# Decoder layers on eight cores: the first weights on another queue, matmuls on zeros at the start, queries ahead of keys, fillers in the first score groups

## The diff under test

Two loads (query weights of 256 KB, key and value weights of 512 KB) are issued by ScalarE at the start of its program instead of SyncE. VectorE first clears the bf16 tiles for identity and mask; TensorE then runs 14 matmuls on them (128 x 512 columns, into bank 7) before the first projection. TensorE projects queries of tiles 0 and 1, then keys of 0 and 1, then queries of tile 2, all ahead of the first scores; VectorE's transposes follow that order, and the casts of identity and mask come before the transposes of the keys. In the first three score groups one such bf16 matmul into bank 7 follows each pair of heads (six in all).

```diff
--- before.py
+++ after.py
@@ -48,6 +48,7 @@
 SCORE_ORDER = (2, 3, 0, 1)
 Q_BANK = (0, 1, 3, 3)
 FILLERS = 1
+WARM = 14
 SCALE_A = float(2 * D) ** -0.5
 SCALE_X = float(DH) ** -0.5
 GONE = -3e38
@@ -125,7 +126,7 @@
                   "g_p": 1, "ln2_ep": 1, "ln2_rs": 1},
 }
 HALF_DMAS = "x_in xt_in".split()
-SEMS = """w_c w_c2 w_bc w_aq w_akv w_rows w_rows2 w_o w_b w_d ctx_in pen_in f0_in pen cast setup a_pad a_one a_bias dve_own0 dve_own1 dve_owna
+SEMS = """warm w_c w_c2 w_bc w_aq w_akv w_rows w_rows2 w_o w_b w_d ctx_in pen_in f0_in pen cast setup a_pad a_one a_bias dve_own0 dve_own1 dve_owna
 a_tq a_tkv a_qr a_kr a_q2 a_kt a_k2 a_vt a_v a_s a_mx a_nt a_qm a_st a_ex a_keep a_pv a_ot a_sa a_sp a_sat
 c_tp c_ct c_k c_v c_kb0 c_kc c_kb1 c_vb
 d_s d_mx d_ex d_vn d_out ln3_ag ln3_ep ln3_rs ln3_done dve_own
@@ -294,10 +295,8 @@
                     sp.dma_start(XT[h][:], xt[:, h * HALF:(h + 1) * HALF].rearrange("(k p) s -> p k s", p=P))\
                         .then_inc(group[h]["xt_in"], 16)
                     if h == 0:
-                        load_weights("a_q", "a_kv", "w_aq")
                         sp.dma_start(BC[:, :], cols).then_inc(s["w_bc"], 16)
                         sp.dma_start(K[:, 0:K_FIRST], consts[:, 0:K_FIRST]).then_inc(s["w_c"], 16)
-                        load_weights("a_kv", "x0_k", "w_akv")
                 sp.dma_start(K[:, K_FIRST:], consts[:, K_FIRST:]).then_inc(s["w_c2"], 16)
                 early = RO["x0_v"][1]
                 for h in range(2):
@@ -431,12 +430,14 @@
                             mm(bank[n % RING][:, :], identb[:], causalb[:].unsqueeze(1).to_broadcast([P, 4, P]),
                                start=True, stop=True)
 
-                def scores(group_):
+                def scores(group_, between=None):
                     for j in (0, 2):
                         for i in SCORE_ORDER[j:j + 2]:
                             score(group_, i)
                         for i in SCORE_ORDER[j:j + 2]:
                             hide_later(group_, i)
+                        if between:
+                            between(1)
                         if group_ == NJ:
                             fill(HPT * group_ + j + 2)
 
@@ -649,16 +650,24 @@
                     last.then_inc(g["d_v"], 1)
 
 
+                def keep_on(n):
+
+                    for _ in range(n):
+                        mm(bank[7][:, :], identb[:], causalb[:].unsqueeze(1).to_broadcast([P, 4, P]), start=True, stop=True)
+
+                pe.wait_ge(s["warm"], 2)
+                keep_on(WARM)
                 for t in range(2):
                     project_queries(t)
+                for t in range(2):
                     project_keys(t)
+                project_queries(2)
                 values(0)
-                scores(0)
-                project_queries(2)
-                scores(1)
+                scores(0, keep_on)
+                scores(1, keep_on)
                 project_keys(2)
                 values(1)
-                scores(2)
+                scores(2, keep_on)
                 project_queries(3)
                 project_keys(3)
                 scores(3)
@@ -912,6 +921,9 @@
                         A(qT[h][:, blk, :], m_[0][:, blk * HALF:(blk + 1) * HALF], ACT.Identity,
                           bias=col("d_q")[:, blk:blk + 1], scale=1.0 / D).then_inc(g["d_q"], 1)
 
+                for name, end, done in (("a_q", "a_kv", "w_aq"), ("a_kv", "x0_k", "w_akv")):
+                    cols_ = slice(WO[name][0], WO[end][0])
+                    act.dma_start(W[:, cols_], weights[:, cols_]).then_inc(s[done], 16)
                 act.wait_ge(s["a_pad"], 5)
                 A(first[:], nm[0][:, 0:1], ACT.Exp)
                 act.wait_ge(s["w_c"], 16)
@@ -1404,6 +1416,8 @@
                     V.tensor_tensor(v_d[h][:], m_[2][:, :].rearrange("p (t d) -> p t d", t=HN),
                                     row("d_v").unsqueeze(1).to_broadcast([P, HN, D]), ALU.add).then_inc(g["d_va"], 1)
 
+                v.memset(identb[:], 0.0).then_inc(s["warm"], 1)
+                v.memset(causalb[:], 0.0).then_inc(s["warm"], 1)
                 for t in (0, 1, 3):
                     v.memset(bank[t][:, :].rearrange("p (c e) -> p c e", e=2 * DH)[:, :, DH:2 * DH], 0.0).then_inc(s["a_pad"], 1)
                 for n in range(2):
@@ -1413,13 +1427,13 @@
                 v.memset(qw[:], 0.0).then_inc(s["setup"], 1)
                 for t in range(2):
                     turn_queries(t)
+                v.wait_ge(s["w_c"], 16)
+                V.tensor_copy(identb[:], ident).then_inc(s["cast"], 1)
+                V.tensor_copy(causalb[:], const("later")).then_inc(s["cast"], 1)
+                for t in range(2):
                     turn_keys(t)
-                    if t == 0:
-                        v.wait_ge(s["w_c"], 16)
-                        V.tensor_copy(identb[:], ident).then_inc(s["cast"], 1)
-                        V.tensor_copy(causalb[:], const("later")).then_inc(s["cast"], 1)
+                turn_queries(2)
                 maxima(0)
-                turn_queries(2)
                 maxima(1)
                 turn_keys(2)
                 maxima(2)
```

## What the kernel has to compute

```python
x = inputs @ W_qkv + b_qkv
x = x.reshape(Bv, HEADS, Sv, -1)          # 4, 16, 512, 48
q, k, v = jnp.split(x, 3, axis=-1)
qk = jnp.einsum('bhse,bhte->bhst', q, k) * scale
attn = jax.nn.softmax(qk + causal_mask, axis=-1)
sa = jnp.einsum('bhst,bhte->bhse', attn, v).reshape(Bv, Sv, -1)
return sa @ W_out + b_out
# then, with a layernorm after each residual sum:
# cross-attention to the context, a mixture of 8 experts (2 chosen) with a shared one,
# attention over the batch's tokens, windowed cross-attention with rotary positions,
# a second mixture of 8 gated experts with a shared one
```

## Baseline

| | us |
|---|---|
| median of 3 runs (lowest to highest) | 357.28 (353.63 to 357.5) |
| time of the profiled execution | 354.96 |
| its span on the slowest core | 353.4 |
| spans of the 8 cores | 344.2 to 353.4 |
| TensorE busy, slowest core | 304.3 (86%) |
| VectorE / ScalarE / GpSimd busy | 219.8 / 129.5 / 96.3 |
| first attention's projections and first scores | up to about 40 |

### Profiler output for the unedited kernel

How to read it: one execution, slowest core, us unless ns; L and a number is a source line. 1 busy time by engine, 2 the same in 40 slices (tenths; PEclk the granted TensorE clock), 3 DMA queues, 4 the chain that set the end, 5 groups by cost and what they waited for, 6 DMA issues and landing times.

```text
span 353.4 us, 6444 instructions; the slowest of 8 cores (344.2 to 353.4 us)
## 1 busy us (share of the span) xinstructions
PE 304.3 (86%) x1799; PEld 213.8 (60%) x1799; DVE 219.8 (62%) x536; ACT 129.5 (37%) x313; POOL 96.3 (27%) x112
## 2 busy tenths in 40 slices
PE   2799899999999598857989898986799889999981
PEld 1354423444436455846778577843399789999981
DVE  2446424555423779556677742443449999999993
ACT  1011133434252134406543210501146466666650
POOL 3433111112332210023220110051135455555521
PEclk9969858999999999988999989999989999999997
DMA  6998000000000000000000070004016446665200
GB/s 145 319 277 297 12 0 3 0 3 2 1 2 0 0 3 0 1 2 0 1 2 0 1 211 0 0 0 135 0 46 174 141 135 181 180 172 158 75 17 30
DMA packets 13970, 24.09 MB, mean 68 GB/s; under 512 B 2088, under 2 KB 8304, under 8 KB 13552
## 3 DMA queue, kind: packets, MB, share of 16 engines
q1 hardware_dynamic: 13936, 23.68, 22.8%
HBM read 23.41 MB, written 0.26 MB: 67 GB/s over the span
## 4 chain that ended last, share of the span: by engine, by line
PE 63%; DVE 16%; issue 11%; ACT 4%; DMA 2%; POOL 1%; DVEq 1%; SPq 0%; POOLq 0%; ACTq 0%
PE bank L462 6%; PE bank L773 6%; PE bank L334 6%; PE bank L416 6%; PE bank L774 5%; PE bank L775 5%; PE bank L471 3%; PE bank L615 3%; PE bank L339 3%; PE bank L395 3%; PE bank L424 2%; PE bank L707 2%; DMA W<-in_weights 2%; PE bank L431 2%; DVE stats L1097 2%
## 5 line engine op out<-in xcount | busy, mean ns | idle before, releaser
L1080 POOL TENSOR_TENSOR w13l<-fbuf,w13h 128x512 fp32r<-128x512 f32 x36 | 46.9, 1306 | 41.3 <-ACT w13h L943 40.0
L1201 DVE TENSOR_REDUCE nm<-bank 128x1 f32<-128x128 f32 (+3 forms) x64 | 28.4, 486 | 32.5 <-PE bank L424 32.4
L773 PE MATMUL bank<-XTh,w13h 128*128 128x256 f32 x144 | 41.5, 288 | 1.8 <-DVE XTl L1515 1.8
L774 PE MATMUL bank<-XTh,w13l 128*128 128x256 f32 x144 | 41.3, 287 | 0.0
L775 PE MATMUL bank<-XTl,w13h 128*128 128x256 f32 x144 | 41.2, 286 | 0.0
L416 PE MATMUL bank<-r_a 32*128 32x128 f32 (+3 forms) x128 | 37.7, 530 | 1.0 <-DVE nm L1201 0.5
L462 PE MATMUL bank<-r_a 32*128 32x512 f32 (+3 forms) x128 | 32.5, 528 | 0.7 <-ACT r_d L829 0.7
L1569 DVE TENSOR_TENSOR w2l<-fbuf,w2h 128x256 fp32r<-128x256 f32 x36 | 29.1, 807 | 1.1 <-ACT w2h L949 0.3
L773 PEld LDWEIGHTS bank<-XTh,w13h 128*128 128x128 f32 x144 | 28.1, 195 | 2.0 <-issue 2.0
L775 PEld LDWEIGHTS bank<-XTl,w13h 128*128 128x128 f32 x144 | 28.2, 196 | 0.0
L774 PEld LDWEIGHTS bank<-XTh,w13l 128*128 128x128 f32 x144 | 28.2, 196 | 0.0
(11 more groups left out here) (219 smaller groups left out, 608.2 us busy)
## 6 DMA issues: line engine op xcount, KB each, us to landing
fbuf<-in_experts SPq DMA_DIRECT2D x36, 256.0 KB, 3.1
fbuf<-in_experts SPq DMA_DIRECT2D x36, 128.0 KB, 2.8
fbuf<-in_f SPq DMA_DIRECT2D x1, 2304.0 KB
W<-in_weights SPq DMA_DIRECT2D x1, 1544.0 KB, 20.8
W<-in_weights SPq DMA_DIRECT2D x1, 1280.0 KB, 11.3
W<-in_weights SPq DMA_DIRECT2D x1, 776.0 KB, 13.2
BR<-in_rows SPq DMA_DIRECT2D x1, 516.0 KB, 18.6
XT<-in_xt SPq DMA_DIRECT2D x2, 256.0 KB, 5.9
```

Of the source, the lines that this page charges most:

```text
L773: mm(dst, lh, rh, start=start, stop=False, skip_group_check=True)
L774: mm(dst, ll, rh, start=False, stop=False, skip_group_check=True)
L1080: pool.tensor_tensor(w13l[:, c % N13], raw13[:, c % NR], w13h[:, c % N13].bitcast(F32), ALU.subtract)\
L1201: V.tensor_reduce(nm[t % 2][:, at_:at_ + 1], bank[n % RING][:, 0:cols], AX.X, ALU.max)\
```

## Measured

Slower: a run takes 4.3% more time than it did.

The changed kernel took 371.76 us (median of 6 executions, 369.34 to 374.61) against 354.81 us before (353.63 to 357.5): ratio 1.043, 95% interval 1.037 to 1.049. It is slower, where I had forecast 353.2 us, faster.

The account below looks back on a forecast made before the run. TensorE was taken to bound the kernel, first waiting for weights, then running without pause through the score groups. 357.3 - 3.1 (start) - 1.5 (clock) + 0.8 (fillers) = 353.5, shaded to 353.2 us; range 348.0 to 357.5.

Parts of the forecast that it names:

- The step that failed: Clock over the whole kernel: only the first dip's removal counted, a gain of 1.5 us; dips near 41 us and beyond left out.
- The step on the start: Before the first scores: full-speed first key projection, earlier key weights and third tile's queries taken ahead together save about 3.1 us.
- the term that I had for them: First key projection: matmuls on zeros ahead of it give it the second one's pace, saving 1.9 us on the path.
- my 0.5 to 1.5: Start: sending the key weights from ScalarE's queue issues them earlier, estimated at 0.5 to 1.5 us.
- The step on the fillers: Score groups: six added matmuls cost 0.1 to 0.2 us each on the path, about 0.8 us, partly overlapping waits for maxima.
- The step on the early dip: Core 0's clock of 0.57 from 20 to 25 us: busier first microseconds remove this dip, gaining 1.5 us, at most 2.4.
- the forecast of a gain over 1%: Whole kernel: faster by over 1%, given a chance of 0.55.
- The rival that I named: Fillers at full busy time, later x half and key weights, clock dips only moving later: about 361 us; slower, chance 0.07.

## Afterwards

### Why the prediction was wrong

**The main cause of the measured 4.3%.** Pairs of cores fell to a third level of TensorE's clock, 0.81 of full speed, at 12 to 15 us and stayed at it, with stretches at 0.50 in between, until about 174 to 180 us. Every one of the six executions had one to three pairs with such a low mean clock. Those cores averaged 367.4 us at a mean clock of 0.862, the others of the same executions 350.1 us at 0.944; the slowest core sets the time. In the traced execution the low cores had 127 us at 0.81 and 53 us at half speed, the two others none and 41 us, so about four fifths of the clock that they lost beyond the others is the 0.81 level. Between two cores of that execution that differ in this, 13.1 of 17.9 us were lost between the second transpose of the row maxima, at 55 to 58 us, and the second layer's experts, in stages that the change leaves as they were.

**The step that failed.** The sum had one term for the clock, a gain of 1.5 us from removing the first dip; whatever came later was put at nothing, as dips that "can move with the earlier start in either direction". The 0.81 level was neither in the sum nor among the rivals, and the cores that held it ended some 17 us later than the others (367.4 against 350.1).

**What brings the level, and what holds it.** The runs answer the first question in part. A variant of the changed kernel with ten more float32 matmuls on real data behind the first five projections had all eight cores at 0.81 from 14.2 to 16.1 us on, in its traced execution; the unaltered changed kernel had six cores in the first result, two of eight in one later trace and none in another; the kernel before had none. So a longer dense start brings it on more cores, in one traced execution each. The fillers are not needed: without them two cores fell at 14.2 and 14.4 us, and in the first result the clock of the slowest core fell before its first filler at 15.6 us. A dense start is not sufficient: with 28 zeros, and both key projections at full speed on all eight cores, none fell. Nor is the start the only place: pairs fell to 0.81 at 191, 264, 268, 272, 317 and 319 us in three variants.

The second question is open, and it is the one that decides the time. In all those later traces the level lasted 1.9 to 15.2 us at a stretch and cost little: the kernel with ten more matmuls took 362.95 us, within the 362 to 366 us expected of it without a held level. Only in the first result was it held for some 160 us. Executions with low mean clocks did occur later, 2 of 19 of the changed kernel on two chips (Q and R) and 2 of 53 of the kernel before on three (P, Q and R), but none of them was traced, and in each the low cores were the four of one die, where the first result often had one pair of a die alone. Taking away the zeros (0 of 10 executions and 1 of 14), the fillers (0 of 4) or the new queue (0 of 4), adding the zeros alone to the kernel before (0 of 10), doubling them (1 of 4) and adding the ten matmuls (0 of 6) could not tell what holds it, since the whole change rarely showed it on Q and R and was not run on P. The kernel before, at 353.6 to 357.5 us in six executions, shows no sign of it beside the result's six of six; but the record doesn't say that these ran on the same chip, so that the change tipped the chip into it is argued, not shown. A state of the chip of that result is the rival that stands, and with it the possibility that the change itself costs nothing like 4.3%: on chip R the ratio was 1.0005.

The Trainium skill, "TensorE: Matmul & The Clock Gate", Part 1, section "Seeing it yourself", tells of a peak-current limiter that takes a die to 13/16 of the clock once three of its cores run dense matmuls, and holds it while the load lasts. The level agrees: 13/16 is 0.8125, the rows say 0.81. Two things differ, and there the measurement decides: cores 2 and 3 kept their clock beside 0 and 1 of the same die, and in the stage with the most matmuls per microsecond, from 300 to 340 us, core 6 was busy for 38.8 of 40 us at a clock of 1.00.

**The step on the start was right.** I had put 3.1 us on the earlier keys, the projection at full speed and the queries taken ahead. The first score came at 14.8 us on the mean of eight cores instead of 17.6: 2.8 us. Both key projections together took 3.60 to 3.67 us on six of the eight cores instead of 3.75 and 1.88. The parts fit too: zeros alone, added to the kernel before, brought the first score forward by 1.9 us, the term that I had for them, and with the weight loads back on SyncE's queue it came 0.8 us later, within my 0.5 to 1.5.

**The step on the fillers was too high.** I had put 0.8 us on them. From the first score to the first transpose of the row maxima, with the same 3.4 us at half speed from 20.1 or 20.2 us on, two cores took 19.65 and 19.69 us without the six fillers, and two took 20.01 and 20.02 us with them: 0.3 to 0.4 us, so under 0.1 us each. It is the small error of the sum. A larger one is its base: 357.3 us was the median of three executions, and six give 354.81, so 2.5 us of the forecast time was scatter.

**The step on the early dip failed.** I had reckoned that busier first microseconds would remove the first stretch at half clock, worth 1.5 us. In two later profiled executions of the changed kernel, on chips Q and R, without the 0.81 level but for 3.5 us on two cores, the opposite happened: before the change four of the eight profiled cores had a clock of 1.00 over the first 40 us, with it three of sixteen. (The chip of the trace before is not recorded.) The level of half speed came back elsewhere, too. Core 5 of the changed kernel on chip R from 100 to 120 us, then core 5 of the kernel before (the clock is the third number from the end):

```profile
100.00:110.00 10.00, 10.00 (x47) 6.07 (x44) 1.27 (x4) 1.90 (x7) 1.84 (x5) 0.50 0.00 0
110.00:120.00 10.00, 8.98 (x39) 6.29 (x38) 6.60 (x17) 0.38 (x1) 0.64 (x1) 0.66 0.00 0
```

```profile
100.00:110.00 10.00, 9.46 (x76) 6.18 (x75) 3.17 (x10) 2.29 (x9) 3.01 (x6) 1.00 0.00 0
110.00:120.00 10.00, 6.04 (x29) 4.20 (x28) 7.21 (x20) 2.06 (x5) 2.40 (x4) 1.00 0.01 2
```

At half speed the first ten microseconds carried 47 matmuls, at full speed 76 (a rough comparison, as the two kernels are not at quite the same point of the program there). Over all executions on chip R (cores with a mean clock under 0.89 left out) the mean clock fell from 0.9545 to 0.9425; the cores lose 233 us per unit of clock, so 2.8 us, more than the 2.0 us that the change saves at equal clock. This is where the gain went: on that chip the changed kernel took 357.3 us against 356.3, ratio 1.0005 (0.9943 to 1.0067). Even without a held 0.81 level the forecast of a gain over 1% would have missed. The zeros go with about half of the lost clock: without them the changed kernel had a mean clock of 0.9473 on that chip, with them 0.9425, and its cores ended 1.5 us earlier on the mean. Why a denser start leads to more half speed later is not shown.

**The rival that I named** (fillers at full cost and slower loads, 361 us) is not what happened: on cores 0, 3 and 6 the key weights landed at 8.2 to 8.9 us instead of 10.1 to 10.3, and the second half of x at 9.8 to 11.0 us instead of 11.6 to 12.2. Only its last part, that clock dips move to later stages, came near what was measured on the three later chips.

### What to carry to other kernels

A few microseconds saved at the start of a kernel that TensorE bounds are worth what the clock leaves of them; forecast the clock as a term of its own, from the spread of mean clock and span over the cores and executions, and read its slope there (here 0.01 of clock is 2.3 us). Judge warming matmuls by the whole kernel and not by the first projection: here they made that one 1.8 us faster, and in the changed kernel on chip R the cores ended no earlier with them. Time such a change on more than one chip before believing a gain or a loss of some per cent, and list the clock of every core. Then look into the trace as well: a mean clock shows only a level that is held for long, and the variant with ten more matmuls, judged by its means alone, would have been taken to refute what its trace shows on all eight cores. When a variant loses an effect, run the unaltered kernel beside it on the same chip; four variants here were first run without it, and could not be read until it was there.

### What the hardware showed that I had not expected

- TensorE's granted clock has a third level, 0.81, beside 1.00 and 0.50 (2.4 and 1.2 GHz). Two neighbouring cores enter it together (in all 15 first falls of a pair in these traces the two are within 0.21 us, each counted from its own start); the other pair of the die need not. Core 7 of the first result, from 60 to 100 us and from 106 to 120 us:

```profile
60.00:100.00 40.00, 39.43 (x253) 15.74 (x252) 20.54 (x51) 14.68 (x38) 9.28 (x20) 0.81 0.00 1
106.00:120.00 14.00, 13.15 (x85) 8.73 (x77) 6.56 (x17) 2.21 (x8) 2.86 (x5) 0.81 0.00 0
```

- How long it lasts differs widely: some 160 us, with spells at half speed, in the first result; 3.5 us on two cores of the same kernel on chip R; 8 to 15 us after ten more matmuls. In the second layer's experts it ended after 15.2 us each time, with TensorE as busy after it as before (core 4 with the loads back on SyncE's queue: 14.33 of 15.20 us busy at 0.81, then 10.64 of 11.20 at 1.00).
- Executions with low mean clocks came in 6 of 6 of the same kernel in the first result, and in 1 of 6 and 1 of 13 on two later chips.
- The recorded clock of the first microseconds is not the pace. In the kernel before it reads 1.00 throughout the first 20 us, yet the first key projection took 3.75 us and the next, of the same work, 1.88. The trace holds no clock record at all before 13.3 to 15.7 us there, and the view shows that as 1.00; with the 14 zeros the records begin at 4.3 to 7.3 us. Read durations there, not the clock.
